# Masked attention: products with the values behind the first score of a unit, two units late

## The diff under test

The products of a unit with the values (`attend`) move from behind its successor's four scores to behind the first score of the unit two later. The turn of the maxima moves from the start of unit two to behind score two of unit one, the turn of the output to behind the products in unit three. The turned items take other places in the ring (7 and 14 in place of 9 and 8). The maxima are made from one unit further ahead, with three in place of two units of section one ahead of the loop. On VectorE the normalisation stands between the two heads' reductions of unit three.

```diff
-        OUT_ITEM, NEG_ITEM = 8, 9
+        NEG_ITEM, OUT_ITEM = 7, 14
         def score_item(u, j):
-            return 4 * u + j + (2 if u >= 2 else 0)
+            return 4 * u + j + (1 if 4 * u + j >= NEG_ITEM else 0) + (1 if 4 * u + j + 1 >= OUT_ITEM else 0)
         def exps_until(n, item):
-            return 16 * n + item + 1 - (2 if item >= NEG_ITEM else 1 if item == OUT_ITEM else 0)
+            return 16 * n + item + 1 - (2 if item >= OUT_ITEM else 1 if item >= NEG_ITEM else 0)
         def maxima_of(n, u):
-            return (n + 1, u + 2) if u < 2 else (n + 2, u - 2)
+            return (n + 1, QT - 1) if u == 0 else (n + 2, u - 1)
...
             turn_max(0)
-            first_maxima(1, 1)
+            for qt in range(1, QT - 1):
+                first_maxima(1, qt)
             for n in range(SECTIONS):
                 pe.wait_ge(s_negdma, 32 * (n + 1))
                 for u in range(UNITS):
                     ahead, qt = maxima_of(n, u)
-                    if u == 2:
-                        if n > 0:
-                            turn_output(n - 1)
-                        if n + 1 < SECTIONS:
-                            turn_max(n + 1)
                     if ahead < SECTIONS and qt == 0:
                         queries_loaded(pe, M, ahead)
                     for j in range(4):
                         score(n, u, j)
                         if ahead < SECTIONS:
                             maximum(ahead, qt, j // 2, j % 2)
-                    if u > 0:
-                        attend(n, u - 1)
-                    elif n > 0:
-                        attend(n - 1, UNITS - 1)
-            attend(SECTIONS - 1, UNITS - 1)
+                        if j == 0:
+                            if UNITS * n + u >= 2:
+                                attend((UNITS * n + u - 2) // UNITS, (u - 2) % UNITS)
+                            if u == 3 and n > 0:
+                                turn_output(n - 1)
+                        if j == 2 and u == 1 and n + 1 < SECTIONS:
+                            turn_max(n + 1)
+            for u in (UNITS - 2, UNITS - 1):
+                attend(SECTIONS - 1, u)
             turn_output(SECTIONS - 1)
...
-                        if u == 1 and j == 0 and n > 0:
+                        if u == 1 and j == 1 and n > 0:
                             output_out(n - 1)
...
-            def reduce_maxima(n, qt):
-                for h in range(2):
+            def reduce_maxima(n, qt, heads=(0, 1)):
+                for h in heads:
...
-            for qt in range(2):
+            for qt in range(QT - 1):
                 reduce_maxima(1, qt)
             for n in range(SECTIONS):
                 for u in range(UNITS):
                     ahead, qt = maxima_of(n, u)
-                    if u == 2:
-                        if n + 1 < SECTIONS:
-                            negate_max(n + 1)
-                        if n > 0:
-                            normalise(n - 1)
+                    if u == 1 and n + 1 < SECTIONS:
+                        negate_max(n + 1)
                     if ahead < SECTIONS:
-                        reduce_maxima(ahead, qt)
+                        reduce_maxima(ahead, qt, (0,))
+                    if u == 3 and n > 0:
+                        normalise(n - 1)
+                    if ahead < SECTIONS:
+                        reduce_maxima(ahead, qt, (1,))
```

## The computation

```python
q = _heads(query_states @ Wq.T + bq)      # 16 heads of 16
k = _heads(key_states @ Wk.T + bk)
v = _heads(value_states @ Wv.T + bv)
scores = jnp.einsum('bhqd,bhkd->bhqk', q, k) / jnp.sqrt(jnp.float32(DH))
scores = scores + verse_bias + pad_bias
probs = jax.nn.softmax(scores, axis=-1)
ctx = jnp.einsum('bhqk,bhkd->bhqd', probs, v)
```

## The kernel as it stood

| what | us |
|---|---|
| median of 3 runs | 856.44 |
| the profiled execution's own time | 856.68 |
| its span | 854.9 |
| TensorE busy over the span | 734.1 |
| VectorE busy over the span | 648.3 |
| ScalarE busy over the span | 480.3 |
| reductions of `wide` (L1612), 128 of them | 150.8 |
| exponentials (L1586), 256 of them | 134.1 |

### Profiler output for the unedited kernel

One profiled execution on the slowest core, in us unless ns is written; L12 is line 12 of the kernel. 1 busy time (PEld: TensorE's weight loads), 2 busy tenths in 40 slices (PEclk: granted clock), 3 DMA queues, 4 the chain that ended last, 5 costly groups with the idle time before them and its releaser, 6 DMA issues. The chain is left out here.

```text
span 854.9 us, 11193 instructions
## 1 busy us (share of the span) xinstructions
PE 734.1 (86%) x4000; PEld 404.5 (47%) x4000; DVE 648.3 (76%) x959; ACT 480.3 (56%) x759; POOL 255.0 (30%) x307
## 2 busy tenths in 40 slices
PE   3885999999999999999995945566999999998548
PEld 3564655555555555555543821232344444443334
DVE  7874789898989899898883958856788888882153
ACT  4493767667666667666650244312677777777200
POOL 0000556665665656565674000013000000000010
PEclk9898999999999999999996958675799999999958
DMA  7220001010100001000063089868000000000001
GB/s 212 99 99 20 19 13 32 1 32 13 31 13 16 29 13 32 13 13 13 12 240 122 18 110 116 93 170 127 2 1 2 3 2 2 2 2 1 8 0 50
DMA packets 31278, 38.36 MB, mean 45 GB/s; under 512 B 6976, under 2 KB 21488, under 8 KB 31224
## 3 DMA queue, kind: packets, MB, share of 16 engines
q1 hardware_dynamic: 26328, 36.53, 18.4%
q10 hardware_dynamic: 4896, 1.12, 0.7%
HBM read 25.55 MB, written 11.57 MB: 43 GB/s over the span
## 5 line engine op out<-in xcount | busy, mean ns | idle before, releaser
L712 POOL TENSOR_TENSOR rot_pair_sum<-rot_probs 128x256 f32<-128x256 f32 x256 | 230.7, 934 | 220.0 <-DVE rot_probs L762 220.0
L1612 DVE TENSOR_REDUCE msk_row_max<-msk_wide 128x1 f32<-128x1024 f32 x128 | 150.8, 1220 | 33.0 <-PE msk_wide L1471 32.9
L1586 ACT ACTIVATE msk_probs<-msk_ring 128x512 f32<-128x512 f32 x256 | 134.1, 604 | 35.8 <-PE msk_ring L1482 35.7
L670 ACT ACTIVATE rot_probs<-rot_scores 128x1024 f32<-128x1024 f32 x128 | 124.2, 1024 | 29.5 <-PE rot_scores L567 20.3
L581 PE MATMUL rot_acc<-rot_probs,rot_values 128*64 128x512 f32 x512 | 123.2, 602 | 2.1 <-DVE rot_probs L762 2.1
L1471 PE MATMUL msk_wide<-mk_keys,mq_queries 50*128 50x512 f32 x256 | 106.0, 508 | 11.7 <-PEq L1292 6.0
L1482 PE MATMUL msk_ring<-mq_queries,mk_keys 52*128 52x512 f32 x256 | 99.6, 469 | 14.1 <-ACT msk_probs L1586 10.0
L762 DVE TENSOR_SCALAR rot_probs<-rot_probs 128x1024 f32<-128x1024 f32 x128 | 94.8, 747 | 20.2 <-ACT rot_probs L670 20.1
L648 ACT ACTIVATE rot_swapped<-rot_proj 32x512 f32<-32x512 f32 x128 | 72.2, 564 | 33.6 <-PE rot_proj L538 31.7
L1482 PEld LDWEIGHTS msk_ring<-mq_queries,mk_keys 52*128 52x128 f32 x256 | 44.3, 191 | 86.8 <-ACT msk_probs L1586 56.2
L1712 POOL TENSOR_TENSOR kept_x<-kept_x,fl_bo 128x256 f32<-128x256 f32 x8 | 5.5, 716 | 227.3 <-issue 227.3
(11 more groups left out here) (234 smaller groups left out, 1053.3 us busy)
## 6 DMA issues: line engine op xcount, KB each, us to landing
scratch_attended_t<-rot_out_t SPq DMA_DIRECT2D x16, 256.0 KB, 2.0
mk_keys<-scratch_keys_hi SPq DMA_DIRECT2D x8, 512.0 KB
prep_ctx_rows<-in_ctx SPq DMA_DIRECT2D x2, 1024.0 KB, 10.0
first_w_rows<-in_L_xattn_Wkv SPq DMA_DIRECT2D x16, 128.0 KB, 2.5
scratch_keys_hi<-prep_k_hi SPq DMA_DIRECT2D x8, 256.0 KB, 2.4
scratch_keys_lo<-prep_k_lo SPq DMA_DIRECT2D x8, 256.0 KB, 2.8
early_ctxT_hi<-scratch_attended_t SPq DMA_DIRECT2D x1, 2048.0 KB, 11.0
mk_keys<-scratch_keys_lo SPq DMA_DIRECT2D x4, 512.0 KB
```

The source lines that it names most:

```text
L670: act.activation(probs[kt % 4][:, :], scores[kt % 2][:, :], ACT.Exp, scale=DH0 ** -0.5) \
L712: last = pool.tensor_tensor(pair_sums[PAIR_SLOT[g]][:, at], first[:, at], second[:, at], ALU.add)
L1586: act.activation(probs[(4 * unit + j) % SLOTS][:, :], ring[score_item(u, j) % BANKS][:, :], ACT.Exp) \
L1612: dve.tensor_reduce(row_max[n % 2][:, qt, h:h + 1], wide[h][:, :], AX.X, ALU.max).then_inc(s_red, 1)
```

## Timing with the edit

The kernel now needs 7.8% more time.

The changed kernel takes 925.54 us (median of 4 runs, 919.84 to 933.72) against 858.03 us for the kernel before beside it: ratio 1.078, 95% interval 1.073 to 1.083. The profiled executions have spans of 925.4 and 854.9 us, 70.5 us apart.

What follows compares the result with a forecast made beforehand. The new loop through head zero's split maxima was to bound a unit at 3.2 us. From 856.4 us, plus 22 (fourteen sections with maxima), less 3 (last two), plus 1 (tail) gave 876.4; predicted 877 us, range 865 to 889.

Steps and rivals of the forecast that it cites:

- the unit is bound by the split maxima: Masked attention: products between the halves of head zero's maxima make a new loop, 3.2 us a unit against 2.67.
- the change cuts ScalarE's loop: Products between scores zero and one give ScalarE three full banks; last two sections, without maxima, win about 3 us.
- The price of the turns: Per section: turn of the output adds 1.1 us inside the new loop; turn of the maxima hides beside a reduction.
- The clock: TensorE's clock in the masked attention: no term in the sum, no change of clock forecast.
- The other side: Head zero's reduction fits beside scores two and three: unit 2.45 us, 842 us; faster by over 0.5% had chance 0.12.
- The small terms: One more unit of products in the tail costs 1 us; extra maxima ahead of section zero fall in a wait.

## Looking back

### Why the prediction had the direction right and the size wrong

Forecast were 877 us, with 865 to 889 as range; measured were 925.5 us, a ratio of 1.078. (The masked attention has 16 sections of four units; a unit makes four scores, zero to three, and while maxima are still to be made, four halves of maxima beside them.) The main cause is the split of one reduction's input. TensorE issues the products with the values between the two halves of head zero's row maxima. With the products alone moved there the kernel before has the ratio 1.069; moved one score later, behind both halves, it has 1.006. In the full change the same step brings 925.5 down to 877.9 us. Of 65.7 us lost between the first and the 15th turn of the output, up to 36.7 are the longer waits themselves, and at least 29.0 follow from them through TensorE's clock.

- **That the unit is bound by the split maxima: right.** Forecast were 3.2 us a unit for the loop of first half, products, second half, reduction and release; at full clock it is 3.27 us (products 1.00, second half to reduction 0.56, reduction and release 1.28, first half 0.43). The 0.46 us for the second half behind the products were 0.1 us short.
- **That the change cuts ScalarE's loop: wrong.** The prediction had ScalarE work on three full banks and gave 0.4 us a unit to sections without maxima. With a ring of three banks, a score waits for the exponential of the third score before it. The products stand somewhere in every four scores, and wherever they stand, the score behind them and the score ahead of the next ones are tied by one exponential. Old loop: score zero, exponential, score three. New loop: score one, exponential, score zero. In a unit without maxima, at full clock, 2.60 us were measured in place of 2.67, with ScalarE idle 0.60 us as before. The 3 us to be won there were not there; with the low clock those two sections took 37.5 us in place of 24.6.
- **The price of the turns: too low.** Forecast was a section of 13.9 us; at full clock it is 15.11. The turn of the output (1.10 us forecast) lies inside the loop with 1.03 us. The turn of the maxima was called hidden and costs 0.32 us. VectorE's normalisation was not priced: the last score of unit three waits for it, and it stands behind head zero's reduction. This costs 0.69 us net; with the normalisation ahead of both reductions a section fell from 15.11 to 14.43. The slightly longer units make up the rest. That is 2.81 us a section in place of 1.6.
- **The clock: the step that failed by most, at least 29.0 of the 48.5 us missed.** The sum had no term for it and gave no reason: all terms were taken at the full clock that the kernel before had throughout this stretch (1.00), as if longer waits left it alone. Over the first twelve sections it had a mean of 0.85, over the last two 0.56. With the longest wait filled by useless matmuls, the sections stayed at full clock and 15.10 us, and the kernel took 897.2 us. With the normalisation moved ahead of the reductions, so with that wait shorter and nothing added, the mean over the twelve was 0.98. These two kernels ran on different chips, and the changed kernel was not run beside either. A difference between chips is still an unlikely cause: the kernel before took 858.0 us beside the changed kernel and 859.9 and 856.5 us beside these two.
- **The other side**, a unit of 2.45 us, did not come: even with the products alone moved, behind both halves, it is 2.61 us, and there the loop through ScalarE sets it.
- **The small terms: not settled.** The sum had 1 us for one more unit of products at the end. Outside the 14 intervals the changed kernel lost 4.8 us (70.5 less 65.7), but the start of the first score alone differs by over 4 us among the kernels (592.58 to 597.06 us).

So by the traces, without the fall of the clock this kernel would have ended near 896 us, still above the range; the turns and the gain that was not there account for that.

### What to carry to other kernels

Before work is moved in an in-order queue, list every pair of instructions that it will stand between, and ask who waits for the second one: here the products came to stand between two halves of one reduction's input, a loop that was not the one being mended. Moving work around this ring of three banks won 0.07 us a unit where 0.4 was counted on: count the loop again in the new order before counting a gain. Where, as here, filling a wait brings the clock back, a sum of waits at full clock is a lower bound, and a wait that costs 0.68 us by itself can cost three times that.

### What the runs showed of the hardware that was not expected

TensorE's granted clock fell in a loop where it was some 80% busy at full clock (15.88 of 20 us from 670 to 690), and where none of its waits for another engine was longer than 1.6 us. In the changed kernel it is 1.00 from 670 to 690 us and 0.50 from 640 to 650 us, in the same loop. Windows of the changed kernel:

```profile
640.00:650.00 10.00, 10.00 (x44) 3.23 (x36) 5.74 (x7) 5.49 (x11) 0.00 (x0) 0.50 0.00 0
670.00:690.00 20.00, 15.88 (x98) 6.56 (x98) 13.26 (x16) 11.67 (x23) 0.00 (x0) 1.00 0.01 1
```

The Trainium skill ("TensorE: Matmul & The Clock Gate", A second HAM failure mode: psum-queue depth-cycling) describes short idle times between groups of matmuls that make the clock swing between its two levels; the trace agrees, with levels of 1.00 and 0.50 and at most 1.6 us of idle time. For the kernel it describes it gives a median matmul of full-clock length, with the throughput lower. The trace agrees there too: the median matmul of the products has 617 ns in the changed kernel, as in the kernel with the filled wait at a clock of 1.00. The cost shows in the mean, 769 ns against 618 before, because in the low stretches a unit's products took 1.93 us in place of 1.06.

The lower clock also holds on without any wait to speak of. In the changed kernel with the products moved one score later, behind score one, the clock fell between 788 and 790 us, behind a stretch in which TensorE was busy 1.16 of 2.00 us, and was at half to the end of the loop. Units without a turn then took 4.07 us, with no wait of TensorE for another engine longer than 0.4 us, while the kernel before ran through the same sections at full clock. A window of the kernel with the products behind score one:

```profile
790.00:820.00 30.00, 27.25 (x101) 10.00 (x100) 2.44 (x8) 11.77 (x22) 0.00 (x0) 0.56 0.00 1
```

TensorE was busy 27.25 of 30 us in it. A busy share can thus be high because the clock is low. Why the clock didn't come back there was not tried.
